# Variances with columns on partitions, one parameter array, later zero fills and another order of POOL's transfers, in an audio tower with a recurrence and a graph layer

## The chip, the cores and the metric

The kernel runs on one core of one Trainium2 chip. The metric is the device time of one execution in microseconds (us); lower is better. PE is the matrix engine (TensorE), PEld its weight loads, DVE the vector engine, ACT the scalar engine, POOL the GpSimd engine, SP the engine that only issues transfers.

## The reference

Three layers follow each other on x of shape (16, 750, 64), all in fp32 (helpers and argument lists left out):

```python
# 1. convolution over time, no padding, 16 taps: (16, 735, 64); then h = layernorm(y)
w_eff = cos(phases) * w_real - sin(phases) * w_imag
# 2. two recurrent layers of width 128 over 735 steps
for l in range(2):
    h_t = tanh(h_{t-1} @ A[l].T + x_t @ B[l].T + b)        # 735 dependent steps
    x = layernorm(x + hs @ C[l].T + c + x @ D[l].T + d) * ln_w[l] + ln_b[l]
y = x @ out_W.T + out_b                                     # and a residual, and a layernorm
# 3. graph attention over 262144 edges (+ self loops), 4 heads of 4
e = leaky_relu(a_src[src] + a_dst[dst]); alpha = segment_softmax(e, dst)
agg = segment_sum(h[src] * alpha, dst) + b_gat
scores = layernorm(agg).mean(heads); w = softmax(top_2(scores)) # gates of 4 experts
out = sum_e gate_e * (gelu(x @ W1[e] + b1[e]) @ W2[e] + b2[e])
```

## The kernel before

The work has four stages. **Setup:** SP loads the edges and x, ACT issues 27 small loads of the parameters (L660-L661, one semaphore `s_par` for all), SP fills `starts` and `states` with zeros in 28 transfers of 1024 KB (L443-L450), and DVE packs the edges into sort keys, waits for all parameters (L1085) and folds the weights. **Pipeline:** `for i in range(FIRST, LAST + 1)`, i from -2 to 50, 16 slots j each. A chunk is 16 time steps, 256 columns (W); 46 chunks pass through the stages `conv`, `n0`, `l0`, `m0`, `l1`, `m1`, `out`, `gat`, each some iterations after the last. In a slot PE does one recurrent step of each layer (`step`, L1543, 128x16 outputs) and then one piece of the rest (`fillers`): a tap of the convolution (L1626), the mixing products (L1589, L1590, L1602, L1603), the variances (`variance`, L1557, slots 1, 3, 4, 6) and the spreads of the inverse roots (`spread`, L1569, slots 10 to 13). An fp32 product stands in the trace as two passes, each a weight load and a matmul; counts "x" are passes. After slot 6 DVE makes all four inverse roots of an iteration at once (`roots`, slot 7: 14 linked operations on 256 columns, L1188 to L1200), and PE's first spread waits for them.

**Beside the pipeline** runs one long side program, cut into steps: the sorting of the keys (DVE, with turns through PE and ACT), then eight searches (`line` k = 0 to 7, with picks on PE), then four window counts (L966-L975), then the places of all nodes (`place`, L1012), and further counts 4 to 7. A hand-made table gives out the steps: `PHASES` is what comes, `QUOTA` how many DVE steps each slot takes, `SETUP_STEPS` how many are done before the parameters are waited for. What is left after i = 50 runs at once behind the loop. **Transfers by POOL:** 184 gathers of key windows (L591, eight groups of 23) and 92 scatters of node rows (L601), in program order; group 4 waits for the first window count, the scatters for `place`. After the last scatter comes `first_rows` (L606) and then the **edge loop** (L612-L619): 67 rounds of 16 gathers, with DVE scanning behind them and PE and ACT doing the experts of 46 chunks beside it. A **tail** merges lanes, gates the experts and stores.

Of the kernel before, what the change touches and what calls it, by code (L numbers as in the profile page):

```python
# [5 lines left out]
def audio_tower_program(nc, x_t, conv_wr, conv_wi, phases, in_w, in_b, a_w, b_w, b_b, c_w, c_b, d_w, d_b,  # L6
                        ln_w, ln_b, out_w, out_b, w_gat, att_src, att_dst, b_gat, gamma, beta,
                        w1, b1, w2, b2, edges, out):
# [19 lines left out]
    P = 128  # L28
    B, T, C, H = 16, 735, 64, 128
    TAPS = 16  # L30
# [5 lines left out]
    STEPS = 16  # L36
# [33 lines left out]
    with ctx:  # L70
# [18 lines left out]
        RING = sb("ring", [P, 24 * W])  # L89
        ring_at = [0]  # L90

        def in_ring(n):
            part = RING[:, ring_at[0] * W:(ring_at[0] + n) * W].rearrange("p (k c) -> p k c", c=W)
            ring_at[0] += n
            assert ring_at[0] <= 24
            return part
# [3 lines left out]
        Z, sq, nw = in_ring(2), in_ring(4), in_ring(4)  # L100
# [29 lines left out]

        wr = sb("wr", [P, TAPS // 2, P])
        wi = sb("wi", [P, TAPS // 2, C])
        ph = sb("ph", [P, TAPS // 2])
# [3 lines left out]
        aw, bw, cw, dw = [sb(n, [P, 2, H]) for n in ("aw", "bw", "cw", "dw")]  # L137
        bd0 = sb("bd0", [P, 2, H])
        cols = sb("cols", [P, 24])
        outw = sb("outw", [P, P])  # L140
        wgat = sb("wgat", [P, F])
        wg = sb("wg", [P, ROW])
        att_t = sb("att_t", [P, 2, F])
        vecs = sb("vecs", [P, 5, F])
        w1s = sb("w1s", [P, EXPERTS, H])
        w2s = sb("w2s", [P, EXPERTS, C])
        b2row = sb("b2row", [1, EXPERTS * C])
# [7 lines left out]
        select = sb("select", [P, 4, P])  # L155
# [87 lines left out]
        IN_B, C_B, D_B, LN_W, LN_B, OUT_B, B1, B_B, Z_B = 0, 1, 3, 5, 7, 9, 10, 14, 16  # L243
        ATT_S, ATT_D, BGAT, GAMMA, BETA = range(5)

        s_par = sem("params_loaded")
        s_edge = sem("edges_loaded")
        s_x = [sem(f"x_loaded{k}") for k in range(2)]
# [96 lines left out]
        NPAR = 27  # L345
        ZEROED = (HEADS + ST) * 16
        CONSTS = 13
# [42 lines left out]
        QUOTA = [1, 1, 1, 1, 1, 1, 1, 0, 0, 0, 1, 1, 1, 0, 1, 1]  # L390
        SETUP_STEPS = 18
# [44 lines left out]
        def _(sp):  # L436
            sp.dma_start(raw, edges).then_inc(s_edge, 16)
            sp.dma_start(XT[0:C, :], x_t).then_inc(s_x[0], 16)
            sp.dma_start(XT[C:P, 0:XC - B], x_t[:, B:XC]).then_inc(s_x[1], 16)

            sp.wait_ge(s_init, 3)
            zero = starts_d.rearrange("(p n) h -> p (n h)", p=P)
# [84 lines left out]
        def _(pool):  # L527
# [6 lines left out]
            link.did(pool.memset(select[:, :, :], 0.0))  # L534
# [15 lines left out]
            for k in range(4):  # L550
                pool.wait_ge(s_const, 5)
# [1172 lines left out]
```

## Time and profile before

| | us |
|---|---|
| median of 3 runs | 3435.6 (3431.7 to 3438.74) |
| profiled execution, time | 3453.17 |
| profiled execution, span | 3451.4 |
| PE busy | 2168.3 (63%) |
| DVE busy | 1568.6 (45%) |
| ACT busy | 827.2 (24%) |
| POOL busy | 1516.6 (44%) |
| mean granted TensorE clock | 0.584 of full speed |

The stages by the trace: setup from 0 to 134.7, the pipeline to 1741.7, POOL's last scatters to 1819.3, the edge loop to about 3250, the tail to 3451.4. Busy shares are means over stages with different limits, so each stage is read by itself. The granted clock is 1.00 (2.4 GHz) or 0.50 (1.2 GHz) at any moment; a value between is a mean over a stretch.

### The profile page before, as it was taken

The page shows a single profiled execution, that of the slowest core. Times are in us where ns is not written, and L with a number is a line of the kernel's source. Part 1 is how long each engine was busy: PE and PEld are TensorE (multiplying, and loading weights), DVE is VectorE, ACT ScalarE, POOL GpSimd, SP SyncE. Part 2 cuts the span into 40 slices and gives each one's busy share as a digit, 9 for nine tenths or more (in the row PEclk, how much of TensorE's full clock was granted, in tenths as well). Part 3 has the DMA queues.
Part 4 walks back from the last instruction along what each step waited for, and adds up shares of the span by engine and source line. Part 5 has one row for each costly group of instructions (what it writes and reads, how often), then busy time and mean ns, then how long its engine had stood idle before and what let it go on. Part 6 is the DMA issues. An engine that isn't in the chain of part 4 may idle for free.

```text
span 3451.4 us, 30294 instructions
## 1 busy us (share of the span) xinstructions
PE 2168.3 (63%) x7804; PEld 1593.5 (46%) x7804; DVE 1568.6 (45%) x4557; ACT 827.2 (24%) x2506; POOL 1516.6 (44%) x1472
## 2 busy tenths in 40 slices
PE   0289999999999999899815777777777740000000
PEld 0167777777777777677503444444444420000000
DVE  3586565566755343434412333333333333333477
ACT  0023333333333322333202333323332310000000
POOL 1000000000000353005777777777777777777784
PEclk9856676666765655665555555555555555555555
DMA  9300000000000000000001111111111111111321
GB/s 335 133 1 1 1 2 1 2 1 1 2 1 26 6 9 7 2 1 10 12 5 25 30 31 31 31 30 30 30 30 30 30 28 18 20 18 18 119 64 30
DMA packets 127259, 104.03 MB, mean 30 GB/s; under 512 B 77281, under 2 KB 116097, under 8 KB 122305
## 3 DMA queue, kind: packets, MB, share of 16 engines
q1 hardware_dynamic: 69727, 72.80, 6.6%
q0 software_dynamic: 46288, 16.33, 5.5%
q10 hardware_dynamic: 11154, 13.76, 1.1%
q8 instruction: 49, 0.80, 0.1%
q14 instruction: 41, 0.34, 0.0%
HBM read 41.25 MB, written 61.57 MB: 30 GB/s over the span
## 4 chain that ended last, share of the span: by engine, by line
PE 34%; POOL 24%; DVE 16%; issue 10%; DMA 10%; ACTq 2%; ACT 2%; DVEq 0%; POOLq 0%; SPq 0%
POOL gathered L617 17%; PE bank L1543 10%; DMA gathered<-node_rows,ix_st 9%; PE bank L1569 5%; PE bank L1557 4%; PE bank L1626 4%; POOL ends L627 4%; POOL starts L601 3%; ACTq L661 2%; PE bank L1590 2%; PE bank L1602 1%; PE bank L1533 1%; PE bank L1589 1%; PE bank L1535 1%; PE bank L1580 1%
## 5 line engine op out<-in xcount | busy, mean ns | idle before, releaser
L617 POOL DMA_INDIRECT gathered<-node_rows,ix_st x1072 | 1085.6, 1013 | 341.3 <-issue 304.5
L1543 PEld LDWEIGHTS bank<-ring,aw 128*128 128x128 f32 x2940 | 642.7, 275 | 144.0 <-issue 55.2
L680 ACT ACTIVATE ring<-bank,cols 128x16 f32<-128x16 f32 x1472 | 380.2, 274 | 985.5 <-PE bank L1543 958.4
L1543 PE MATMUL bank<-ring,aw 128*128 128x16 f32 x2940 | 575.5, 311 | 10.1 <-ACT ring L680 8.7
L581 POOL DMA_INDIRECT keys_a<-keys,lane_at x1 | 1.2, 1167 | 1056.8 <-DMA keys<-keys_b 1056.8
L1279 DVE TENSOR_TENSOR sc_e<-gathered,fil 128x32 f32<-128x32 f32 x134 | 29.1, 217 | 846.0 <-DMA gathered<-node_rows,ix_st 846.0
L1651 PE MATMUL bank<-XT,w1s 128*128 x368 | 217.5, 695 | 260.0 <-ACT area L754 260.0
L591 POOL DMA_INDIRECT area<-keys,line x184 | 199.2, 1083 | 413.1 <-DVE area L968 208.8
L1626 PE MATMUL bank<-XT,wr 128*128 128x256 f32 x736 | 300.9, 501 | 4.5 <-issue 4.5
L1665 PE MATMUL bank<-ident,lane_mg 128*128 128x128 f32 x8 | 2.1, 441 | 442.4 <-DVE lane_mg L1322 442.4
L1656 PE MATMUL bank<-w2s,area 128*128 128x64 f32 x736 | 253.2, 448 | 29.5 <-ACT area L754 29.5
L1569 PE MATMUL bank<-ring,select 128*128 128x256 f32 x368 | 198.0, 637 | 108.6 <-DVE ring L1200 108.1
L1651 PEld LDWEIGHTS bank<-XT,w1s 128*128 128x128 f32 x368 | 94.6, 318 | 359.4 <-ACT area L754 359.4
L1658 PE MATMUL bank<-b2row,ones 1*128 1x64 f32 x736 | 252.2, 444 | 0.0
L1656 PEld LDWEIGHTS bank<-w2s,area 128*128 128x128 f32 x736 | 184.3, 311 | 100.3 <-issue 62.4
L1665 PEld LDWEIGHTS bank<-ident,lane_mg 128*128 128x128 f32 x8 | 1.8, 327 | 442.6 <-DVE lane_mg L1322 442.6
L1658 PEld LDWEIGHTS bank<-b2row,ones 1*128 1x128 f32 x736 | 183.1, 308 | 43.4
L736 ACT ACTIVATE pex<-arg 128x64 f32<-128x64 f32 x134 | 34.3, 256 | 644.7 <-DVE arg L1290 644.7
L1626 PEld LDWEIGHTS bank<-XT,wr 128*128 128x128 f32 x736 | 144.8, 234 | 58.7 <-issue 48.5
L1557 PE MATMUL bank<-ring,mean 128*32 128x256 f32 x368 | 166.2, 547 | 7.4 <-ACT ring L710 1.0
L1569 PEld LDWEIGHTS bank<-ring,select 128*128 128x128 f32 x368 | 89.3, 294 | 126.3 <-DVE ring L1200 123.7
L627 POOL DMA_INDIRECT ends<-states,place x92 | 123.5, 1343 | 35.2 <-issue 27.7
(377 smaller groups left out, 3128.0 us busy)
## 6 DMA issues: line engine op xcount, KB each, us to landing
states<-lane_src SPq DMA_DIRECT2D x24, 1024.0 KB, 29.1
gathered<-node_rows,ix_st POOLq DMA_INDIRECT x1072, 2.4
states<-dump SPq DMA_DIRECT2D x136, 96.0 KB, 2.0
experts_out<-area ACTq DMA_DIRECT2D x47, 256.0 KB, 2.3
XT<-experts_out SPq DMA_DIRECT2D x3, 2944.0 KB, 10.1
starts<-lane_src SPq DMA_DIRECT2D x4, 1024.0 KB, 39.4
XT<-in_x_t SPq DMA_DIRECT2D x1, 3000.0 KB, 22.5
XT<-in_x_t SPq DMA_DIRECT2D x1, 2996.0 KB, 36.4
```

The lines of the kernel that those rows point to most:

```text
L591: pool.indirect_dma_start(win[:, k % 4, n, :], None, keys_lines, bass.IndirectOffsetOnAxis(ap=line[:, k, n:n + 1], axis=0), bounds_check=l ...
L601: pool.indirect_dma_start(starts_d, bass.IndirectOffsetOnAxis(ap=place[:, 0, b:b + 1], axis=0), rows[:, b, HEADS + F:ROW], None, bounds_ch ...
L617: pool.indirect_dma_start(G[:, k, u, :], None, table, bass.IndirectOffsetOnAxis(ap=ix_st[:, k, u:u + 1], axis=0), bounds_check=last_node, ...
L627: pool.indirect_dma_start(ends[:, b, :], None, states_d, bass.IndirectOffsetOnAxis(ap=place[:, 1, b:b + 1], axis=0), bounds_check=last_pla ...
L680: act.activation(hs[l][:, c % 3, j * B:(j + 1) * B], bank[l][:, j * B:(j + 1) * B], ACT.Tanh, bias=cols[:, B_B + l:B_B + l + 1]).then_inc( ...
L1543: mm(at[:, j * B:(j + 1) * B], aw[:, l, :], before_, start=False, stop=True, skip_group_check=True)\
L1557: mm(bank[5][32 * k:32 * k + 32, 0:W], sums[:, 0:32], sq[:, k, :], start=True, stop=True)\
L1569: mm(to, select[:, k, :], nw[:, 3, :], start=True, stop=True).then_inc(s_rb[k], 1)
L1626: last = mm(bank[2][:, 0:W], wr[:, tap, :], XT[:, c * W + 2 * tap * B:c * W + 2 * tap * B + W], start=(tap == 0), stop=(tap == TAPS // 2 - 1))
L1651: mm(bank[e][:, 0:W], w1s[:, e, :], XT[:, ds(c * W, W)], start=True, stop=True).then_inc(s_hidp, 1)
L1656: mm(bank[4 + q][:, e * C:(e + 1) * C], hid[:, e, q * P:(q + 1) * P], w2s[:, e, :], start=True, stop=False)
L1658: last = mm(bank[4 + q][:, e * C:(e + 1) * C], ones[0:1, :], b2row[:, e * C:(e + 1) * C], start=False, stop=True)
```

## The change

- The 26 parameters come as one array `params` (128 x 3320), laid out by the host, in two transfers on ACT's queue; x comes in three parts of both halves (`X_PARTS`), each waited for by the convolution's first chunk that reads it. Two copies of the weights (`in_w`, `out_w`) go to DVE, one clearing of `w1s` falls away, and POOL's `select` matrices fall away.
- SP's 28 zero fills wait for the end of the first chunk of layer 0 (`s_h[0]`).
- A variance becomes two matmuls per chunk that take the squares as weights and one column of `sums` as the moving operand, so that the 256 sums lie on 128 partitions in two columns. The four variances of an iteration fill `bank[5][:, 0:8]`, and `roots` works on 8 columns instead of 256. A spread becomes two matmuls of 128 columns, with a root column broadcast as the weights and `ident` moving. Spreads and norms move from slots 10 to 13 to slots 11 to 14.
- `QUOTA` goes from 13 to 10 steps an iteration, `SETUP_STEPS` from 18 to 12.
- POOL does groups 0 to 3 of the windows, then 60 scatters, then groups 4 to 7, then 32 scatters.

```diff
-        QUOTA = [1, 1, 1, 1, 1, 1, 1, 0, 0, 0, 1, 1, 1, 0, 1, 1]
-        SETUP_STEPS = 18
+        QUOTA = [1, 0, 1, 1, 1, 0, 1, 0, 0, 1, 1, 0, 1, 0, 1, 1]
+        SETUP_STEPS = 12
...
             sp.wait_ge(s_init, 3)
+            sp.wait_ge(s_h[0], STEPS)
             zero = starts_d.rearrange("(p n) h -> p (n h)", p=P)
...
-            for k in range(8):
+            def windows(k):
+
                 pool.wait_ge(s_line, k + 1)
                 if k >= 4:
                     pool.wait_ge(s_post, k - 3)
...
-            pool.wait_ge(s_place, 1)
-            pool.wait_ge(s_zst, ZEROED)
-            for b in range(NB):
+            def start_of(b):
+
                 if b % 2 == 0:
                     pool.wait_ge(s_rows, b // 2 + 1)
...
+            for k in range(4):
+                windows(k)
+            pool.wait_ge(s_place, 1)
+            pool.wait_ge(s_zst, ZEROED)
+            for b in range(60):
+                start_of(b)
+            for k in range(4, 8):
+                windows(k)
+            for b in range(60, NB):
+                start_of(b)
...
-            for dst, src in loads:
-                act.dma_start(dst, src).then_inc(s_par, 16)
+            act.dma_start(PAR[:, 0:CONV_N], params[:, 0:CONV_N]).then_inc(s_par[0], 16)
+            act.dma_start(PAR[:, CONV_N:PAR_N], params[:, CONV_N:PAR_N]).then_inc(s_par[1], 16)
...
-                link(dve.tensor_scalar(X0, bank[5][:, 0:W], EPS, None, ALU.add))
+                link(dve.tensor_scalar(X0, bank[5][:, 0:8], EPS, None, ALU.add))
...
-                    if j in (10, 11, 12, 13):
-                        normed((1, 0, 2, 3)[j - 10], i)
+                    if j in (11, 12, 13, 14):
+                        normed((1, 0, 2, 3)[j - 11], i)
...
-                mm(bank[5][32 * k:32 * k + 32, 0:W], sums[:, 0:32], sq[:, k, :], start=True, stop=True)\
-                    .then_inc(s_var[k], 1)
+                for q in range(2):
+                    last = mm(bank[5][:, 2 * k + q:2 * k + q + 1], sq[:, k, q * P:(q + 1) * P], sums[:, 0:1],
+                              start=True, stop=True)
+                last.then_inc(s_var[k], 1)
...
-                mm(to, select[:, k, :], nw[:, 3, :], start=True, stop=True).then_inc(s_rb[k], 1)
+                for q in range(2):
+                    last = mm(to[:, q * P:(q + 1) * P], nw[:, 3, 2 * k + q:2 * k + q + 1].to_broadcast([P, P]), ident[:, :],
+                              start=True, stop=True)
+                last.then_inc(s_rb[k], 1)
```

**PE, slots 1 to 4 of an iteration in which all stages run, before** (L1590 ends a mixing product, L1557 are the first three variances, L1543 the recurrent steps, L1602 and L1603 the second mixing product, L1626 taps of the convolution):

```order
L1590 MATMUL bank<-ring,bd 128x256
L1557 MATMUL bank<-ring,mean 32x256
L1543 MATMUL bank<-ring,aw 128x16 x4
L1557 MATMUL bank<-ring,mean 32x256
L1602 MATMUL bank<-ring,cw 128x256
L1603 MATMUL bank<-ring,dw 128x256
L1626 MATMUL bank<-XT,wr 128x256
L1543 MATMUL bank<-ring,aw 128x16 x2
L1557 MATMUL bank<-ring,mean 32x256
```

The same slots of the changed kernel (L1595, L1558, L1607, L1608 and L1635 are the same operations):

```order
L1595 MATMUL bank<-ring,bd 128x256
L1558 MATMUL bank<-mean,ring 128x1 x2
L1543 MATMUL bank<-ring,params 128x16 x4
L1558 MATMUL bank<-mean,ring 128x1 x2
L1607 MATMUL bank<-ring,params 128x256
L1608 MATMUL bank<-ring,params 128x256
L1635 MATMUL bank<-XT,wr 128x256
L1543 MATMUL bank<-ring,params 128x16 x2
L1558 MATMUL bank<-mean,ring 128x1 x2
```

Each variance has become two matmuls with one column; their weights are the squares.

**DVE, where the places are computed, before.** The row L1012 stands between the norms of iteration i = 45 (L1219 is the norm of slot 10, L1200 the last step of the roots):

```order
L1195 TENSOR_TENSOR ring<-ring 128x256
L1196 TENSOR_TENSOR ring<-ring 128x256
L1197 TENSOR_SCALAR ring<-ring 128x256
L1200 TENSOR_TENSOR ring<-ring 128x256
L1219 TENSOR_TENSOR ring<-ring,bank 128x256
L1012 TENSOR_TENSOR place<-px,miss 128x184
L1017 TENSOR_LOAD rounds_i
L1017 ISA x2
L1018 TENSOR_SCALAR dfl_i<-keys_b 128x1
```

In the changed kernel L1227 is the pipeline's last norm, of i = 49; L954 follows on the keys, L965 to L974 are the window counts:

```order
L1200 TENSOR_TENSOR nw<-nw 128x8
L937 TENSOR_TENSOR line<-counted,line_f 128x23
L947 TENSOR_SCALAR lane_src<-keys_a 128x2048
L950 TENSOR_SCALAR keys_b<-keys_a 128x2048
L1227 TENSOR_TENSOR XT<-XT,bank 64x256
L953 MEMSET keys_a 128x1
L954 TENSOR_TENSOR keys_a<-keys_b 128x2047
L958 TENSOR_SCALAR ix_st<-lane_src 128x8 x2
L965 TENSOR_SCALAR area<-area 128x736
```

and the places come later still:

```order
L1001 SCALAR_TENSOR_TENSOR pr<-pq,lanes,px 128x184
L1004 TENSOR_SCALAR pr<-pr 128x184
L1006 TENSOR_TENSOR pq<-pq,pr 128x184
L1008 SCALAR_TENSOR_TENSOR px<-pq,lanes,px 128x184
L1011 TENSOR_TENSOR place<-px,miss 128x184
L1016 TENSOR_LOAD rounds_i
L1016 ISA x2
```

All four window counts and the places have moved behind the last norm of the pipeline.

**POOL, its transfers between the pipeline and the edge loop**, of before with - and of the changed kernel with + (L591 and L599 are window gathers, L601 and L607 scatters, L581 and L589 the load of the lanes' keys, L606 and L623 `first_rows`):

```order
-L581 DMA keys_a<-keys,lane_at 128x2048
-L591 DMA area<-keys,line 128x32 x184
-L601 DMA starts<-rows,place 262144x4 x92
-L606 DMA first_rows<-node_rows,first_u 128x24
+L589 DMA keys_a<-keys,lane_at 128x2048
+L599 DMA area<-keys,line 128x32 x92
+L607 DMA starts<-rows,place 262144x4 x60
+L599 DMA area<-keys,line 128x32 x92
+L607 DMA starts<-rows,place 262144x4 x32
+L623 DMA first_rows<-node_rows,first_u 128x24
```

As many transfers as before, but the second half of the gathers stands behind 60 scatters that wait for the places.

## Rows read from the trace of the kernel before

**Rows 1.** The page: granted clock of TensorE in 40 equal slices, tenths.

```profile
PEclk9856676666765655665555555555555555555555
```

**Rows 2.** Timeline of DVE, start: start, us, line, op, shapes, [idle <-releaser].

```profile
29.51 1.29 DVE L834 TENSOR_SCALAR keys_b<-keys_a,turn_sgn 128x2048 f32<-128x2048 f32 x1
...
116.41 0.17 DVE L1086 TENSOR_SCALAR trig<-ph 128x8 f32<-128x8 f32 x1 [78.42 <-DMA vecs<-in_beta]
...
134.78 2.36 DVE L842 TENSOR_TENSOR keys_b<-keys_a 128x1024 f32<-128x1024 f32 x2
```

**Rows 3.** The page's DMA issues: count, KB each, us to landing.

```profile
states<-lane_src SPq DMA_DIRECT2D x24, 1024.0 KB, 29.1
...
XT<-in_x_t SPq DMA_DIRECT2D x1, 2996.0 KB, 36.4
```

**Rows 4.** Timeline of PE, the pipeline's first iterations.

```profile
173.42 1.22 PE L1533 MATMUL bank<-ring,bd 64*128 64x256 f32 x2 [4.02 <-DVE ring L1213]
...
193.81 1.22 PE L1569 MATMUL bank<-ring,select 128*128 128x256 f32 x2 [6.62 <-DVE ring L1200]
```

**Rows 5.** Windows: length, PE, PEld, DVE, ACT, POOL busy, PEclk, DMA share, GB/s.

```profile
412.20:439.20 27.00, 25.90 (x143) 20.06 (x142) 12.31 (x23) 13.53 (x48) 0.00 (x0) 0.90 0.01 2
...
714.00:715.00 1.00, 1.00 (x4) 0.39 (x4) 0.00 (x0) 0.32 (x2) 0.00 (x0) 0.76 0.00 0
...
1568.90:1605.60 36.70, 36.58 (x116) 28.11 (x115) 17.11 (x35) 10.93 (x40) 21.45 (x21) 0.50 0.06 10
...
222.30:1605.60 1383.30, 1303.87 (x5347) 995.13 (x5347) 749.43 (x1236) 466.68 (x1728) 128.04 (x114) 0.65 0.02 4
```

**Rows 6.** Lines of PE in 222.3:1605.6, then in 1636.3:1742, L1569 with its idle time.

```profile
L1569 PE MATMUL bank<-ring,select 128*128 128x256 f32 x330 | 175.5, 630 | 60.5 <-DVE ring L1200 60.0
...
L1569 PE MATMUL bank<-ring,select 128*128 128x256 f32 x22 | 13.0, 702 | 17.3 <-DVE ring L1200 17.3
```

**Rows 7.** Timeline of PE, second variance of a chunk and what follows.

```profile
708.57 1.06 PE L1557 MATMUL bank<-ring,mean 128*32 128x256 f32 x2
...
709.56 1.22 PE L1602 MATMUL bank<-ring,cw 128*128 128x256 f32 x2
```

**Rows 8.** Timeline of PE in the setup: matmuls of one column.

```profile
125.47 0.99 PE L1482 MATMUL bank<-cols,dw 128*128 128x1 f32 x4
...
126.32 0.99 PE L1482 MATMUL bank<-cols,mean 128*128 128x1 f32 x4
```

**Rows 9.** Timeline of DVE: two linked steps of the setup, first and last of roots.

```profile
117.31 0.17 DVE L1093 TENSOR_SCALAR trig<-trig 128x16 f32<-128x16 f32 x1
...
117.52 0.18 DVE L1094 TENSOR_TENSOR trig<-trig 128x16 f32<-128x16 f32 x1
...
162.26 0.42 DVE L1188 TENSOR_SCALAR ring<-bank 128x256 f32<-128x256 f32 x1
...
167.70 0.42 DVE L1200 TENSOR_TENSOR ring<-ring 128x256 f32<-128x256 f32 x1
```

**Rows 10.** Timeline of POOL between the pipeline's end and the edge loop.

```profile
1578.00 0.99 POOL L591 DMA_INDIRECT area<-keys,line  x1 [208.80 <-DVE area L968]
...
1699.79 1.02 POOL L601 DMA_INDIRECT starts<-rows,place  x1 [0.30 <-issue]
...
1820.64 1.01 POOL L617 DMA_INDIRECT gathered<-node_rows,ix_st  x1 [0.30 <-issue]
```

**Rows 11.** Timeline of SP near the pipeline's end.

```profile
1716.76 27.70 SPq L464 DMA_DIRECT2D node_rows<-rows  x16
```

**Rows 12.** Timeline of DVE near the pipeline's end.

```profile
1573.40 2.29 DVE L955 TENSOR_TENSOR keys_a<-keys_b 128x2047 f32<-128x2047 int32 x1
...
1575.75 0.53 DVE L966 TENSOR_SCALAR area<-area 128x736 int32<-128x736 int32 x1
...
1578.23 0.18 DVE L975 SCALAR_TENSOR_TENSOR lo<-line,counted 128x23 f32<-128x23 uint32 x1
...
1741.25 0.42 DVE L1227 TENSOR_TENSOR XT<-XT,bank 64x256 f32<-64x256 f32 x1 [1.31 <-PE bank L1569]
```

More of the change, by code:

```diff
@@ L129, in audio_tower_program @@
         IX = sb("lane_src", [P, RL + PER], u32)
+        PAR_N = sum(n for _, n in PARAMS)
+        PAR = sb("params", [P, PAR_N])
+        par, par_at = {}, 0
+        for name, n in PARAMS:
+            par[name] = PAR[:, par_at:par_at + n]
+            par_at += n
+        CONV_N = 1032
         wr = sb("wr", [P, TAPS // 2, P])
-        wi = sb("wi", [P, TAPS // 2, C])
-        ph = sb("ph", [P, TAPS // 2])
+        wr_in = par["conv_wr"].rearrange("p (k c) -> p k c", c=C)
+        wi = par["conv_wi"].rearrange("p (k c) -> p k c", c=C)
+        ph = par["phases"]
         trig = sb("trig", [P, 4, TAPS // 2])
@@ L549, in _ @@
                                         fill=BIG, base=P - B, pattern=[[0, 1]], channel_multiplier=-1))
-            for k in range(4):
-                pool.wait_ge(s_const, 5)
-                last = pool.affine_select(out=select[:, k, :], in_=select[:, k, :], compare_op=ALU.not_equal, fill=1.0,
-                                          base=-32 * k, pattern=[[0, P]], channel_multiplier=1)
-            link.did(last)
             pool.memset(ends[:, :, 0:S5], 0.0).then_inc(s_init, 1)
@@ L1135, in _ @@
                               op=ALU.subtract).then_inc(s_weff, 1)
-            for k, v in ((0, ATT_S), (1, ATT_D)):
-                did(dve.tensor_tensor(out=att_t[C:P, k, :], in0=wgat[C:P, :], in1=vecs[C:P, v, :], op=ALU.mult))
+            for k, v in ((0, "att_src"), (1, "att_dst")):
+                did(dve.tensor_tensor(out=att_t[C:P, k, :], in0=wgat[C:P, :], in1=par[v][C:P, :], op=ALU.mult))
             did(dve.tensor_scalar(wg[C:P, HEADS:HEADS + F], wgat[C:P, :], 1.0, None, ALU.mult))
@@ L1685, in taps, with everywhere, below @@
     def taps(w):
-        return w.transpose(1, 2, 0).reshape(64, 8, 2, 64).transpose(2, 0, 1, 3).reshape(P, 8, 64)
+        return w.transpose(1, 2, 0).reshape(64, 8, 2, 64).transpose(2, 0, 1, 3).reshape(P, 512)
     def turned(w):
-        return w.transpose(2, 0, 1)
+        return w.transpose(2, 0, 1).reshape(P, 256)
+    def everywhere(v):
+        return np.broadcast_to(v.reshape(1, -1), (P, v.size))
+    def below(w):
+        return np.concatenate([np.zeros((64, w.shape[1]), w.dtype), w])
```

169 lines of the change are left out of this document (80 added, 89 removed).

## The prediction

> **What bounds the kernel now.** I read the clock row of the page first, then the timelines stage by stage, then the windows. The clock row [rows 1] shows TensorE near its upper level only at the start, about .6 in the pipeline's first half and .50 from there on. In the setup DVE is what all wait for: its 12th sorting step (L834) ends at 30.80 and its 18th soon after, and then it stands for 78.42 us on the last small parameter, until 116.41 [rows 2]. The granted work behind that is short: 134.78 − 116.41 = 18.4 us to the first step that belongs to the loop. In the pipeline PE is the bound: between 222.3 and 1605.6 it is busy for 1303.87 of 1383.30 us [rows 5], and the only wait of size is the one for the roots before the first spread, 60.0 us [rows 6]. The 42 chunks in it take 32.94 us each. Behind the pipeline POOL is the bound: its window gathers started at 1578.00, while the last norm ended at 1741.67 [rows 12], its scatters ran from 1699.79, and the first gather of the edge loop went out at 1820.64 [rows 10], 78.97 us behind the last norm. The edge loop and the tail are not touched.
>
> The profiled execution took 3453.2 us for a span of 3451.4, and the median of the runs is 17.6 lower. I sum against the profiled one and take 17 off at the end.
>
> **Setup: −84.** Twenty-seven transfers become two, and the 28 zero fills, each of which took 29.1 us to land, no longer stand beside them [rows 3]. DVE can go on at the end of the 12th step, 30.80, if the parameters are there; if they share the transfer engines with x until it has landed, at 1.9 + 36.4 = 38.3 [rows 2, 3]. I take 34 for 116.41, −82, with bounds −86 and −78. The folding behind it keeps its 18.4 us. The first two iterations wait for nothing but their own chain. In it the roots are 14 linked operations: 162.26 to 168.12, 5.9 us for 256 columns; two linked operations on 16 columns stand .21 apart, so 14 of them on 8 columns take 2.9 [rows 9]. That is −3.0, and one more sorting step ahead of the norm takes 1.2 back. Sum −84. The next stall, 6.62 us in front of the first spread of i = 0 [rows 4], goes for the same reason but for what the later slot leaves: −5.
>
> **Pipeline, 42 chunks: +60.** Three terms.
>
> *The stall.* The wait is 60.0 us over 42 chunks. The roots end 3 us earlier and the spreads come one slot later, so PE no longer waits: −60 at the clock as it was [rows 6].
>
> *PE's own work.* A variance before is one product of 256 columns with 32 columns of weights, .99 us from start to start [rows 7]. After, it is four passes of one column, each behind a load of 128 columns. The nearest rows are the setup's one-column matmuls: 125.47 to 126.32, .85 us for four passes [rows 8]. Four variances make −.14 × 4 = −.56 us per chunk of that. But those rows stand at the upper level, rows 7 at the lower, and a pass of one column hides nothing of the load behind it, where one of 256 did. I take 0, with bounds of ±.5 us per chunk (±21 us in all). A spread has 256 columns either way. *The Trainium skill ("TensorE: Matmul & The Clock Gate", section "LDWEIGHTS (loading the stationary operand)") says that a load costs by its columns, about 1/1.2 ns each, and not by its rows. By that four loads take .43 us in place of the .99 of rows 7, an estimate from the page; the term would be −.56 × 4 × 42 = −94 and the whole sum +54. Rows 8 don't agree: .21 us per pass is twice that figure.*
>
> *The clock.* This is the large one. A chunk at the lower level takes 36.70 us at a mean clock of .50; one at .90 takes 27.00 [rows 5]. So each us at the upper level gives back (36.7 − 27.0) / (.8 × 27.0) = .45 us. At .65, .30 of the stretch, 415 us or 9.9 per chunk, stood at the upper level. In the trace the clock rises 37 times between 222 and 1640, the one at 714 (.76 in that microsecond [rows 5]) being typical: PE had run the second variance and the second mixing product without a pause [rows 7]. In 24 of the 37 the run that came just before held a variance's 256 columns. The changed kernel has one column there, in four passes made of loads. So I count 13 rises as sure, and take 17, some of the 24 surviving. Each lasts longer than before, since the roots' wait, which stood ahead of the falls, is gone: 14 us instead of 415 / 37 = 11.2. That is 238 us, 5.7 per chunk. A chunk at the lower level has no wait even now (36.58 busy of 36.70 [rows 5]); with 0 to 1 us for loads that are no longer hidden I take 37.4. The waits, 60 us, lie in the fast chunks, so without them each us at the upper level gives .45 + 60 / 415 = .6. 37.4 − 5.7 × .6 = 34.0, against 32.94: +44, and with 15 rises (5.0 per chunk, 34.4) +61. With as few as 13 rises it is +78. I take +60, in which the end of the wait is contained, not added.
>
> **End of the pipeline: −7.** The waits for the roots there are 17.3 us [rows 6]; of the last two chunks, which have nothing else to do, only 3 each goes, in all −14.6. Side steps that used to be done by then lie in it now, at DVE's price some +8.
>
> **POOL behind the pipeline: +184.** The steps per iteration go from 13 to 10, so the searches end only at the pipeline's end, and the keys, all four window counts and the places run behind the last norm. From it: L955 and its neighbours 2.29 + .3; four window counts of 1578.23 + .18 − 1575.75 = 2.66, 10.6 [rows 12]; small steps .5; a transfer of 3.3 and the steps to the places 3.3, both estimates from their counterparts in the pipeline. Places 20 us behind the last norm. Groups 0 to 3 are done long before, but all 92 scatters and the second 92 gathers are still to come, for the order puts 60 scatters ahead of group 4. A gather takes (1699.79 − 1578.00) / 92 = 1.324, and the 92 scatters with `first_rows` 1820.64 − 1699.79 = 120.85 [rows 10]. So 20 + 121.8 + 120.9 = 262.7 in place of 78.97, +184. Nothing hides them; PE and DVE have only the row stores, whose 27.70 us [rows 11] lie under the last 32 scatters (41 us). POOL's 184 transfers can't start before the places, and the order of DVE's rows puts these behind L1227, so only the 20 could come out shorter. The late zero fills (from about 120 us on) end long before the places, cost nothing there, and load the transfer engines while the pipeline uses almost none (share .02 [rows 5]).
>
> **Sum:** −84 − 5 + 60 − 7 + 184 = +148, 3601 on the profiled execution, 3585 on the median.
>
> **Rivals.**
> 1. *The clock stays as it was.* The loads keep PE as active as the 256 columns did. Against it: 24 of 37 rises had these columns in them. Then the pipeline gives its −60 and the sum is +28: 3464.
> 2. *The clock stays up: faster.* In rows 5 the chunk at .90 shows that PE can hold the upper level through most of a chunk, and the only waits of size in a chunk are the roots'. Without them falls may fail to come. If 42 chunks take 29.9 to 28.0 us, the pipeline gives −125 to −210 and the sum is −37 to −122: 3399 to 3314. It decides for faster once the pipeline gives over 88, a chunk under 30.85. *The Trainium skill (same page, section "Why this matters for your kernels") warns of idle gaps between bursts of matmuls as what drops the clock, and this rival is that rule; rows 6 bear it out in that gaps of 1.4 us stand in each chunk, while the stretch at .50 in rows 5 has PE busy for 36.58 of 36.70 and speaks against it.*
> 3. *The clock hardly rises.* If the variances were in every rise, the 42 chunks take 37.4 to 38.7: +188 to +242, sum 276 to 330, 3712 to 3766.
> 4. *The change doesn't do what it says in the setup.* The parameters land behind x and more: DVE waits to 60. Setup −56 instead of −84, sum +176: 3613, inside the range.
>
> **How the numbers follow.** The forecast has .60 (its rival 4 in it), rival 1 .15, rival 2 .14, rival 3 .10. The forecast's own range by the bounds of setup (±4), loads (±21) and rises (±30) is 3545 to 3640. Against the 2 in 10 that may be left out, I leave out rival 2 and the far half of rival 3: 3460 to 3720. A measurement of this kernel can tell about 0.2%, 7 us, from no change. Faster .14 (rival 2), same .02 (a gap between rivals 1 and 2), slower .84.
>
> **What would show it.** Setup: the first trig step of DVE at 31 to 38, the first product of i = 0 (173.42 before [rows 4]) near 90. Pipeline: no idle time before the spreads, a chunk of about 34, a granted clock below .65 between the same chunks. POOL: first scatter 20 us behind the last norm, first gather of the edge loop 263 behind it. The prediction is wrong if the granted clock goes up (then rival 2), or if the scatters start inside the pipeline.

## The result and the profile after

The changed kernel takes 3554.75 us in the median of 4 runs (3505.54 to 3583.25), against 3437.17 us for the kernel before (3431.7 to 3443.39): ratio 1.0265, 95% interval 1.0148 to 1.0382. The ratio is of the two quickest runs (mean 3528.4 us), since the other two, over 1.5% above the quickest, count as slow; by the medians it is 1.034. So the change is slower, clear of noise, but the interval doesn't settle whether by more than 2%. The forecast was 3585 with a range of 3460 to 3720. The profiled execution took 3551.24 us with a span of 3549.2, 97.8 more than before.

One correction ahead of all: the text before the prediction and the prediction say that `QUOTA` went from 13 steps to 10. The ones in the old line add up to 12. No term of the sum was worked out from that number. In the expectations below "13 steps" means the old line, which gives 12.

The page of the changed kernel, busy tenths of PE and granted clock in 40 slices (before: [rows 1]):

```profile
PE   2999999999999999995001777777677750000000
...
PEclk8555555756555555755555555555555555555555
```

PE is busy at nine tenths from the second slice on, but its clock falls to the lower level (.50) in the second slice and comes up only here and there. The setup, timeline of DVE (before: [rows 2]) and of PE:

```profile
29.08 1.29 DVE L833 TENSOR_SCALAR keys_b<-keys_a,turn_sgn 128x2048 f32<-128x2048 f32 x1
30.28 0.17 DVE L1086 TENSOR_SCALAR trig<-params 128x8 f32<-128x8 f32 x1
```

```profile
84.53 1.22 PE L1533 MATMUL bank<-ring,bd 64*128 64x256 f32 x2 [5.16 <-DVE ring L1213]
```

DVE doesn't wait for the parameters at all: the 12th sorting step ends at 30.37 and the first trig step (L1086, now from `params`) has started at 30.28. The first product of i = 0 stands at 84.53, at 173.42 before [rows 4]. The pipeline, windows of the same 42 chunks and of one chunk wholly at the lower level (before: [rows 5]):

```profile
126.00:1532.50 1406.50, 1392.70 (x5859) 1223.33 (x5859) 589.87 (x1175) 474.07 (x1728) 106.42 (x93) 0.57 0.05 19
1044.80:1080.60 35.80, 35.68 (x131) 31.28 (x130) 16.25 (x30) 10.93 (x40) 0.00 (x0) 0.50 0.00 1
```

The stretch grew from 1383.30 to 1406.50 us, while the mean clock fell from .65 to .57. A chunk at .50 in which PE has no work of the side program takes 35.80 us, 36.70 before. The trace has 13 stays at the upper level in the 42 chunks with 187.7 us in all; before, 36 with 417.1. A variance and what follows it, timeline of PE (before: [rows 7]):

```profile
912.45 1.01 PE L1558 MATMUL bank<-mean,ring 128*128 128x1 f32 x4
913.32 1.99 PE L1543 MATMUL bank<-ring,params 128*128 128x16 f32 x8
```

Four passes take 913.32 − 912.45 = .87 us, at the lower level, where the old form took .99. Behind the pipeline, timelines of DVE and POOL (before: [rows 10, 12]):

```profile
1666.38 0.42 DVE L1227 TENSOR_TENSOR XT<-XT,bank 64x256 f32<-64x256 f32 x1
...
1666.96 2.29 DVE L954 TENSOR_TENSOR keys_a<-keys_b 128x2047 f32<-128x2047 int32 x1
...
1669.31 0.53 DVE L965 TENSOR_SCALAR area<-area 128x736 int32<-128x736 int32 x1
...
1685.68 0.35 DVE L1011 TENSOR_TENSOR place<-px,miss 128x184 uint32<-128x184 f32 x1
```

```profile
1686.31 1.01 POOL L607 DMA_INDIRECT starts<-rows,place  x1 [158.67 <-DVE place L1011]
```

```profile
1925.14 1.05 POOL L623 DMA_INDIRECT first_rows<-node_rows,first_u  x1 [0.30 <-issue]
1926.50 1.01 POOL L634 DMA_INDIRECT gathered<-node_rows,ix_st  x1 [0.31 <-issue]
```

The last norm ends at 1666.80, the places (L1011) at 1686.03, 19.2 us later; POOL had waited 158.67 us for them. The first gather of the edge loop goes out at 1926.50, 259.7 us behind the last norm, 78.97 before. So the span changes by stages like this: 84.53 − 173.42 = −88.9 to the first product, −7.4 in i = 0 and 1, +23.2 in the 42 chunks, −1.8 in the end of the pipeline, +180.7 behind it, and −8.1 from the first edge gather to the end. The last has no cause that I can name: the part took 1622.7 us in this profile, 1630.8 before, and 1628 to 1634 in the twelve other runs.

### The profile page after: what moved, and what is told of

It is laid out like the page before. It is cut to its first block, busy times and chain, and to the rows that moved or that the text cites. A ratio compares the mean times of both kernels' runs of the same rounds, so it can differ in the third digit from the quotient of the medians.

```text
span 3549.2 us, 31751 instructions
## 1 busy us (share of the span) xinstructions
PE 2261.4 (64%) x8540; PEld 1845.7 (52%) x8540; DVE 1412.7 (40%) x4558; ACT 834.9 (24%) x2506; POOL 1505.6 (42%) x1467
## 4 chain that ended last, share of the span: by engine, by line
PE 42%; POOL 25%; DVE 11%; issue 10%; DMA 9%; ACT 2%; POOLq 0%; DVEq 0%; SPq 0%
POOL gathered L634 16%; PE bank L1543 12%; PE bank L1635 9%; DMA gathered<-node_rows,ix_st 8%; PE bank L1572 5%; PE bank L1558 4%; POOL ends L644 3%; POOL area L599 3%; POOL starts L607 3%; PE bank L1533 1%; PE bank L1595 1%; PE bank L1607 1%; PE bank L1535 1%; PE bank L1594 1%; PE bank L1502 1%
## 5 line engine op out<-in xcount | busy, mean ns | idle before, releaser
L1543 PEld LDWEIGHTS bank<-ring,params 128*128 128x128 f32 x2940 | 703.4, 304 | 107.8 <-issue 26.7
L1543 PE MATMUL bank<-ring,params 128*128 128x16 f32 x2940 | 618.9, 327 | 9.8 <-ACT ring L679 8.4
L589 POOL DMA_INDIRECT keys_a<-keys,lane_at x1 | 1.2, 1170 | 1206.6 <-DMA keys<-keys_b 1206.6
L1635 PE MATMUL bank<-XT,wr 128*128 128x256 f32 x736 | 395.5, 640 | 4.6 <-issue 4.6
L1660 PE MATMUL bank<-XT,params 128*128 x368 | 217.4, 695 | 215.5 <-ACT area L753 215.5
L599 POOL DMA_INDIRECT area<-keys,line x184 | 197.4, 1073 | 213.9 <-DVE line L937 159.1
L1665 PE MATMUL bank<-params,area 128*128 128x64 f32 x736 | 253.2, 448 | 29.5 <-ACT area L753 29.5
L1667 PE MATMUL bank<-params,ones 1*128 1x64 f32 x736 | 252.1, 444 | 0.0
L1665 PEld LDWEIGHTS bank<-params,area 128*128 128x128 f32 x736 | 184.3, 311 | 100.4 <-issue 62.5
L1572 PE MATMUL bank<-ident,nw 128*128 128x128 f32 x736 | 201.8, 424 | 22.7 <-DVE nw L1200 22.7
L1667 PEld LDWEIGHTS bank<-params,ones 1*128 1x128 f32 x736 | 183.0, 306 | 43.3
L1635 PEld LDWEIGHTS bank<-XT,wr 128*128 128x128 f32 x736 | 187.8, 303 | 14.2 <-issue 4.7
L1558 PEld LDWEIGHTS bank<-mean,ring 128*128 128x128 f32 x736 | 157.0, 296 | 39.5 <-issue 25.4
L1572 PEld LDWEIGHTS bank<-ident,nw 128*128 128x128 f32 x736 | 162.3, 304 | 23.2 <-DVE nw L1200 23.2
```

The costliest lines, as they stand in the source:

```text
L599: pool.indirect_dma_start(win[:, k % 4, n, :], None, keys_lines, bass.IndirectOffsetOnAxis(ap=line[:, k, n:n + 1], axis=0), bounds_check=l ...
L1543: mm(at[:, j * B:(j + 1) * B], aw[:, l, :], before_, start=False, stop=True, skip_group_check=True)\
L1558: last = mm(bank[5][:, 2 * k + q:2 * k + q + 1], sq[:, k, q * P:(q + 1) * P], sums[:, 0:1], start=True, stop=True)
L1572: last = mm(to[:, q * P:(q + 1) * P], nw[:, 3, 2 * k + q:2 * k + q + 1].to_broadcast([P, P]), ident[:, :], start=True, stop=True)
L1635: last = mm(bank[2][:, 0:W], wr[:, tap, :], XT[:, c * W + 2 * tap * B:c * W + 2 * tap * B + W], start=(tap == 0), stop=(tap == TAPS // 2 - 1))
L1660: mm(bank[e][:, 0:W], w1s[:, e, :], XT[:, ds(c * W, W)], start=True, stop=True).then_inc(s_hidp, 1)
```

## The experiments

Line numbers shift by a few lines from kernel to kernel. Each ratio is to the kernel before as it ran in the same comparison (medians 3443.62 to 3454.04 us there, 3437.17 above); it can differ in the third digit from the quotient of two medians. Theory: the loss is POOL's chain, pushed behind the pipeline by fewer steps an iteration, and the clock, which lost what the variances' 256 columns gave it. Rivals: the new order of POOL alone costs; the wait for the roots is what dropped the clock.

**1. The old order of POOL.**

```diff
-            for k in range(4):
+            for k in range(8):
                 windows(k)
...
-            for b in range(60):
+            for b in range(NB):
                 start_of(b)
-            for k in range(4, 8):
-                windows(k)
-            for b in range(60, NB):
-                start_of(b)
```

> The changed kernel with POOL's old order alone (all eight groups of gathers, then all 92 scatters). Theory: the 181 us behind the pipeline come from the places and the window counts being late (10 steps an iteration), so the order is worth little here: group 4 starts at the first window count, some 5 us behind the last norm instead of at the places 19 us behind it, and the first gather of the edge loop comes 247 us behind the last norm instead of 260 (-13, some 3540 us). Rival: the order of POOL is what costs; then putting it back gives most of the 181 back (3375 us). Pipeline as in the changed kernel, a chunk near 33.5 us.

Measured: 3556.48 us, ratio to the kernel before 1.0265 (1.0183 to 1.0347). Timeline of POOL, start of group 4 and first edge gather:

```profile
1688.66 1.00 POOL L599 DMA_INDIRECT area<-keys,line  x1 [144.03 <-DVE area L963]
```

```profile
1930.10 1.01 POOL L630 DMA_INDIRECT gathered<-node_rows,ix_st  x1 [0.30 <-issue]
```

The last norm ended at 1683.90, so group 4 started 4.8 us behind it and the edge loop 246.2 us: 13.5 less than in the changed kernel, as expected. Its 42 chunks happened to take 22 us longer (1428.6, with 160.5 us at the upper level), which hides the gain in the time. With the places this late the new order costs 13.5 us, not the 181.

**2. The old quota, new order of POOL.**

```diff
-        QUOTA = [1, 0, 1, 1, 1, 0, 1, 0, 0, 1, 1, 0, 1, 0, 1, 1]
+        QUOTA = [1, 1, 1, 1, 1, 1, 1, 0, 0, 0, 1, 1, 1, 0, 1, 1]
```

> The changed kernel with the old 13 steps an iteration alone (12 steps in the setup stay). The places then fall inside the pipeline, some 65 us before its last norm, and 60 scatters (78 us) run from there, then 92 gathers (122), then 32 scatters (42): the first edge gather 177 us behind the last norm instead of 260, so -83, some 3470 us. Rival (order alone costs): no change by the quota, 3555. If three more DVE steps an iteration delay PE, the pipeline (1582 us from the first product of i = 0 to the last norm) gets longer; I expect under 10 us of that.

Measured: 3468.55 us in the median against 3454.04 for the kernel before, but the ten runs spread over 4% (3371.69 to 3506.49), so the trace (of a run of 3445.77) says more than the time. Timelines of POOL, then of DVE:

```profile
1569.36 1.02 POOL L607 DMA_INDIRECT starts<-rows,place  x1 [262.94 <-DVE place L1011]
```

```profile
1809.74 1.01 POOL L634 DMA_INDIRECT gathered<-node_rows,ix_st  x1 [0.30 <-issue]
```

```profile
1677.68 0.55 DVE L965 TENSOR_SCALAR area<-area 128x736 int32<-128x736 int32 x1 [83.15 <-DMA area<-keys,line]
...
1681.34 0.42 DVE L1227 TENSOR_TENSOR XT<-XT,bank 64x256 f32<-64x256 f32 x1 [0.41 <-PE bank L1572]
...
1707.82 0.55 DVE L965 TENSOR_SCALAR area<-area 128x736 int32<-128x736 int32 x1 [25.84 <-DMA area<-keys,line]
...
1789.38 0.42 DVE L1227 TENSOR_TENSOR XT<-XT,bank 64x256 f32<-64x256 f32 x1 [1.31 <-PE bank L1572]
```

From the first scatter to the first edge gather it is POOL's chain, 240.4 us, as in the changed kernel, but it starts at 1569.36 instead of 1686.31. What I had not seen: DVE reaches the window counts of groups 4 to 7 while the pipeline still runs, and these groups stand behind 60 scatters. DVE takes its instructions in order here: it waits 83.15 us for group 4 and 24.6 to 27.2 for each of the next three, and the norms of the last chunks stand behind these waits. The last norm ends at 1789.80, 123 us later than in the changed kernel, and the edge loop starts 20 us behind it, not 177. That the median came out next to the 3470 expected is luck. The new order of POOL and the old quota don't go together.

**3. Old quota and old order.** Both edits at once; `SETUP_STEPS` stays at 12.

> Both put back: 13 steps an iteration and the old order of POOL. First edge gather 94 us behind the last norm (79 before, plus half an iteration because the setup did six steps fewer), so -166 against the changed kernel: some 3388 us, faster than the kernel before. Against the run with the old quota alone it tells what the new order costs where the places are early: 83 us.

Measured: 3396.15 us, ratio .9847 (.9792 to .9902). The last norm and the first edge gather:

```profile
1645.07 0.42 DVE L1223 TENSOR_TENSOR XT<-XT,bank 64x256 f32<-64x256 f32 x1 [1.31 <-PE bank L1568]
```

```profile
1743.62 1.01 POOL L630 DMA_INDIRECT gathered<-node_rows,ix_st  x1 [0.30 <-issue]
```

98.1 us behind the last norm, 94 expected, 259.7 in the changed kernel. The quota and the order together are worth 162 of the 181 us. With them put back the rest of the change is a gain of 1.5%, clear of noise.

**4. Wide variances.** Both matmuls of a variance move 128 columns of the constant instead of one. `COL` gives the results their places, so that the next variance writes over the columns that nobody reads.

```diff
-                    last = mm(bank[5][:, 2 * k + q:2 * k + q + 1], sq[:, k, q * P:(q + 1) * P], sums[:, 0:1],
+                    last = mm(bank[5][:, COL[k] + q:COL[k] + q + 128], sq[:, k, q * P:(q + 1) * P], sums[:, 0:128],
```

> The changed kernel with each variance matmul 128 columns wide in place of one: the same weights (the squares), sums[:, 0:128] as the moving operand, so 512 columns in the four passes as before the change; the 127 further results are written over by the next variance or read by nobody. Theory: the moving columns of the variance are what the clock's rises hung on, so they come back: over 30 rises in the 42 chunks instead of 13, near 400 us at the upper level instead of 188, a chunk near 31 us instead of 33.5 (-105, some 3450 us). Rival A: the rises went with the change of slots or the end of the wait for the roots: rises stay near 13, time 3550 or, by the extra columns, some 10 us more. Rival B: without the wait for the roots the clock, once up, stays up: well over 500 us at the upper level, a chunk under 30, below 3400.

Measured: 3057.96 us, ratio .8847 (.8800 to .8894). The page's clock row, and the windows of the 42 chunks and of one chunk wholly at the upper level:

```profile
PEclk9589999999998855555555555555555555555555
```

```profile
126.70:1044.00 917.30, 882.13 (x5858) 781.51 (x5858) 587.45 (x1174) 449.77 (x1729) 98.63 (x86) 0.93 0.08 29
736.00:755.60 19.60, 18.95 (x130) 16.98 (x130) 16.19 (x30) 10.15 (x41) 0.00 (x0) 1.00 0.01 2
```

917.30 us instead of 1406.50, at a clock of .93, 797.8 us of it at the upper level. A chunk takes 19.6 us there. My own theory expected 31 us a chunk; what happened is what rival B forecast, and by far: with 128 columns in each variance pass and no wait for the roots the clock stays up. But a variance moves as many columns here as the old form did (four passes of 128 against two of 256), and that stood at .65. So the columns are not the whole of it: see experiments 7 and 9.

**5. Wide variances, old quota, old order of POOL.**

> Wide variances, 13 steps an iteration and the old order of POOL together. In the run with wide variances the first edge gather went out 260 us behind the last norm. With the places and the window counts inside the pipeline it is POOL's own chain of 92 gathers (122 us) and 93 transfers (121 us) from the first window count, which I place 105 us ahead of the last norm in a pipeline of 22 to 25 us per chunk: 138 us behind the last norm, -122, some 2936 us. If DVE, with 13 steps in 22 us, becomes a bound of the chunks, a chunk grows by up to 1.5 us (+63) and the time is near 3000.

Measured: 2953.72 us, ratio .8562 (.8501 to .8624), the fastest kernel of all. The window of the 42 chunks, and POOL at group 4 and at the first edge gather:

```profile
124.70:1100.90 976.20, 935.46 (x6007) 822.38 (x6007) 624.91 (x1238) 450.60 (x1729) 115.31 (x103) 0.89 0.08 29
```

```profile
1088.79 0.99 POOL L599 DMA_INDIRECT area<-keys,line  x1 [128.16 <-DVE area L963]
```

```profile
1329.55 1.01 POOL L630 DMA_INDIRECT gathered<-node_rows,ix_st  x1 [0.30 <-issue]
```

The chain from group 4 takes 240.8 us and starts 143 us ahead of the last norm (1232.0), not 105, so the edge loop starts 97.6 us behind it instead of 138. A chunk takes 23.2 us instead of 21.8, 59 us in all, within the 63 that I had set as the bound. The reason that I had given for it, DVE as a bound, isn't shown: PE stood idle for 40.7 us in place of 35.2, while its time at the lower level grew from 119.5 to 218.5 us.

**6. Half as wide.** As 4, with 64 columns.

> The changed kernel with variance matmuls 64 columns wide: half of the columns that the kernel before had in them. If the moving columns of the variances set the clock, the time lies between the changed kernel and the one with 128 columns (3555 and 3058), with a clock share between .57 and .93 in the pipeline: I expect 3250 and some 500 us at the upper level. If any width above one does it (say the one-column form itself is what hurts), it is 3060; if only the full width does, 3540.

Measured: 3244.24 us, ratio .9408 (.9303 to .9513). The window:

```profile
124.70:1198.20 1073.50, 1046.31 (x5858) 923.96 (x5858) 587.62 (x1174) 457.25 (x1729) 98.65 (x86) 0.78 0.07 25
```

Clock .78, 599.4 us at the upper level, where some 500 was expected: with 1, 64 and 128 columns in a pass, .57, .78 and .93. Each step in width moved the clock, as expected.

**7. The kernel before, spreads and norms one slot later.**

```diff
-                if j in (10, 11, 12, 13):
-                    spread((1, 0, 2, 3)[j - 10], i)
+                if j in (11, 12, 13, 14):
+                    spread((1, 0, 2, 3)[j - 11], i)
```

> The kernel before with its spreads and norms moved from slots 10 to 13 to slots 11 to 14, nothing else: variances of 256 columns stay, and most of the 60 us of waiting for the roots goes. If it was the wait that dropped the clock in the kernel before, the clock stays up as with wide variances: the 42 chunks take under 1150 us instead of 1383, the time is below 3230. If the wait only cost its own time, the 42 chunks take 1320 to 1340 and the time is 3390. If PE's density beside it (32-column weights against four loads of 128) matters too, something between.

Measured: 3388.98 us, ratio .9832 (.9761 to .9903). The window, and the wait for the roots in it:

```profile
220.30:1537.00 1316.70, 1248.59 (x5347) 960.69 (x5347) 746.00 (x1234) 465.98 (x1728) 122.88 (x110) 0.67 0.02 4
```

```profile
L1569 PE MATMUL bank<-ring,select 128*128 128x256 f32 x330 | 173.6, 624 | 47.7 <-DVE ring L1200 46.6 <-DVE ring L1213 0.7
```

The 42 chunks are 66.6 us shorter, but the wait went down only from 60.0 to 46.6 [rows 6]. So most of the gain isn't the wait's own time, and the run can't tell what no wait at all would do. Where the clock falls says more. In the kernel before, the first spread, which waits for the roots, is in slot 10, and 28 of the 37 falls in the 42 chunks lie in slots 10 and 11. Here that spread is in slot 11, and 22 of the 33 falls lie there: most falls moved with the wait.

**8. Early zero fills.** SP's new wait is left out.

```diff
-            sp.wait_ge(s_h[0], STEPS)
```

> The changed kernel without the later start of the zero fills: SP issues its 28 fills straight behind x again. The parameters are 1.7 MB in two transfers on ACT's queue, issued at the start, and the fills stand behind x on SP's queue: they share the engines with 28 MB. Theory (fewer and larger parameter transfers are what frees the setup): the first trig step of DVE moves from 30.3 by under 5 us, the time stays at 3555. Rival (the fills are what delayed the parameters): it moves towards the 116 us of before, the time grows by up to 80 us.

Measured: 3564.05 us, ratio 1.0355 (1.0263 to 1.0446). Timeline of DVE:

```profile
30.04 0.16 DVE L1085 TENSOR_SCALAR trig<-params 128x8 f32<-128x8 f32 x1
```

The trig step stands at 30.04. The late fills do nothing for the setup. By elimination the two transfers in place of 27 do it, for it was the last of the 27 that DVE waited for before [rows 2]; no run tried them alone.

**9. Wide variances, spreads and norms in the old slots.** As 4, with the spreads and norms in slots 10 to 13.

> The kernel with variances 128 columns wide, its spreads and norms put back to slots 10 to 13. The roots are 8 columns and end 3 us earlier than before the change, so some wait comes back in fast chunks: three slots of 1.3 us lie between them and the first spread, up to 1 us of waiting per chunk. Theory (moving columns alone decide the clock): 3058 us plus at most 42 for the waits themselves, clock near .93 in the pipeline. Rival (the wait in each chunk is what drops the clock, and wide variances only show it once the wait is gone): the clock falls again, the 42 chunks take over 1150 us instead of 917 and the time is above 3290.

Measured: 3227.42 us, ratio .9353 (.9309 to .9397). The window, and the spreads' line in it:

```profile
126.20:1211.00 1084.80, 1056.81 (x5859) 916.35 (x5859) 586.66 (x1176) 452.86 (x1729) 100.18 (x88) 0.78 0.07 25
```

```profile
L1574 PE MATMUL bank<-ident,nw 128*128 128x128 f32 x660 | 110.7, 291 | 2.0 <-DVE ring L1213 0.6
```

Neither side had it. The clock fell to .78, but not by the wait: PE waited 2.0 us for the spreads in all 42 chunks, and it stood idle for 28.0 us in all, less than the 35.2 of experiment 4. The clock rose 41 times, about once a chunk, and 36 of its 40 falls lie in slots 0 and 1. The last slots of one chunk, timeline of PE, and the windows of the fall:

```profile
733.38 0.68 PE L1574 MATMUL bank<-ident,nw 128*128 128x128 f32 x4
733.90 1.28 PE L1543 MATMUL bank<-ring,params 128*128 128x16 f32 x8
735.31 0.70 PE L1533 MATMUL bank<-ring,bd 64*128 64x256 f32 x2
```

```profile
735.00:736.00 1.00, 0.86 (x5) 0.43 (x4) 0.97 (x2) 0.48 (x2) 0.00 (x0) 1.00 0.00 0
736.00:737.00 1.00, 1.00 (x8) 0.95 (x8) 0.96 (x2) 0.27 (x1) 0.00 (x0) 0.96 0.00 0
737.00:738.00 1.00, 1.00 (x4) 0.82 (x5) 1.00 (x2) 0.27 (x1) 0.00 (x0) 0.50 0.00 0
```

Between 733.90 and 735.31 only the recurrent steps run (slots 14 and 15, 16 columns each), and at 736.92 the clock falls. In experiment 4 the last spread is followed by one such slot, not two (timeline of PE; the clock stays up through it):

```profile
733.97 0.69 PE L1574 MATMUL bank<-ident,nw 128*128 128x128 f32 x4
...
734.86 0.69 PE L1574 MATMUL bank<-ident,nw 128*128 128x128 f32 x4
...
736.05 0.70 PE L1533 MATMUL bank<-ring,bd 64*128 64x256 f32 x2
```

**10. More weights in the old variance.** The kernel before, with 128, 32, 64 and 32 columns of weights.

```diff
-                mm(bank[5][32 * k:32 * k + 32, 0:W], sums[:, 0:32], sq[:, k, :], start=True, stop=True)\
+                at, wide = ROW_OF[k]
+                mm(bank[5][32 * at:32 * at + wide, 0:W], sums[:, 0:wide], sq[:, k, :], start=True, stop=True)\
```

> The kernel before with its variances' weights wider where the rows of the bank allow it: 128, 32, 64 and 32 columns of the constant in place of 32 four times (mean 64), the rows above the first 32 being written over by the next variance; 256 moving columns as before, same results. Rival to 'moving columns alone': what counts is how much of the array works, and the old variance of 32 weight columns filled a quarter of it. Then the clock gains: the 42 chunks take under 1330 us instead of 1383 and the time is 3390 or less. If only moving columns count, the clock does as before and the time is 3440 (loads of more columns add under .2 us a chunk).

Measured: 3445.83 us, ratio .9975 (.9943 to 1.0007). The window:

```profile
218.40:1582.30 1363.90, 1282.09 (x5346) 1002.48 (x5346) 750.29 (x1236) 466.99 (x1728) 123.83 (x111) 0.66 0.02 4
```

Clock .66 against .65 [rows 5]: the rival doesn't hold, as far as twice the mean width can tell.

**11. The kernel before with fewer steps.** QUOTA and SETUP_STEPS of the changed kernel.

> The kernel before with the changed kernel's QUOTA (10 steps an iteration) and SETUP_STEPS (12), nothing else. Theory: this alone carries the loss behind the pipeline: places 19 us behind the last norm, group 4 of the gathers (POOL's old order) 5 us behind it, first edge gather 248 us behind it instead of 79, so +169; fewer DVE steps beside PE change the pipeline by under 20 us: 3605 us. Rival (the loss needs the new order): under +20, 3460.

Measured: 3646.18 us, ratio 1.0561 (1.0513 to 1.0609). Group 4, the last norm and the places, the first edge gather:

```profile
1765.91 0.99 POOL L591 DMA_INDIRECT area<-keys,line  x1 [150.05 <-DVE area L968]
```

```profile
1760.73 0.42 DVE L1227 TENSOR_TENSOR XT<-XT,bank 64x256 f32<-64x256 f32 x1
...
1780.27 0.35 DVE L1012 TENSOR_TENSOR place<-px,miss 128x184 uint32<-128x184 f32 x1
```

```profile
2006.85 1.01 POOL L617 DMA_INDIRECT gathered<-node_rows,ix_st  x1 [0.30 <-issue]
```

The edge loop starts 245.7 us behind the last norm (1761.15), where 248 was expected. The two numbers alone carry 167 of the 181 us lost behind the pipeline; the other 14 are the new order (experiment 1). The time is 41 more than expected. Of that, 19 is a later last norm, and 17 lies in the base: I had counted from 3436, and the kernel before took 3453.72 in this comparison.

**12. Slot 14 filled.** As 9, with a product in slot 14 that nobody reads, ahead of layer 1's step.

```diff
+                if l == 1 and j == 14:
+                    mm(bank[1][:, W:2 * W], wr[:, 0, :], wr[:, 0:2, :].rearrange("p k c -> p (k c)"), start=True, stop=True)
```

> The run with wide variances and spreads in the old slots 10 to 13, with one more product in slot 14 that nobody reads (256 columns, weights and moving operand both constants of the convolution; it stands in layer 1's step). In that run PE waited for the roots for nothing (2.0 us over 42 chunks) and yet the clock fell once per chunk, just behind slots 14 and 15, in which only the recurrent steps of 16 columns run; with the spreads in slots 11 to 14 only slot 15 is that thin and the clock stayed up. Theory: it is the stretch of two thin slots that drops the clock. Then filling slot 14 brings the clock back: the 42 chunks take 920 to 960 us instead of 1085, of which up to 20 us are the added product's own, and the time is 3060 to 3110. Rival (the place of the spreads themselves, or of the norms and roots, matters): the fill only costs, 3230 to 3260.

Measured: 3124.05 us, ratio .9052 (.9009 to .9094). The window:

```profile
126.30:1120.00 993.70, 963.10 (x5942) 848.83 (x5942) 586.60 (x1176) 453.00 (x1728) 97.38 (x85) 0.88 0.08 27
```

More work made the 42 chunks 91 us shorter: 993.70 instead of 1084.80, clock .88 instead of .78, 18 rises instead of 41. That speaks for the thin stretch and against its rival, but it is 34 us above the upper end expected, and the rest of the way to 917 isn't explained by it.

## Why the prediction came out as it did

**Setup, −84: −88.9.** DVE's start lay at the lower bound, 30.28 for 34: the parameters were there ahead of it. The late fills, which the text named beside the transfers as a reason, have no part (experiment 8).

**First stall, −5: −7.4** over i = 0 and 1.

**POOL behind the pipeline, +184: +180.7.** The places came 19.2 us behind the last norm (20), the first edge gather 259.7 (262.7). Experiments 1 and 11 divide it: 167 by the two numbers that hold the places back, 14 by the order. This term decided the sign.

**The pipeline, +60: +23.2.** The direction was right; here lies the miss of the size. The clock did what was forecast: the +60 is the sum for 15 rises of 14 us, 210 us at the upper level (the 17 rises that the text takes first would give +44), and 13 rises with 187.7 us came. With these in place of the 210 the term would have been +75. What was mis-sized is what a us at the upper level gives back, .45, and .6 with the waits. The .45 compares a chunk of 143 passes with one of 116 [rows 5]: the first held work of the side program, the second didn't. The changed kernel has two chunks of the same 155 passes, one at each level:

```profile
1263.20:1300.60 37.40, 37.28 (x155) 32.55 (x154) 11.42 (x27) 10.93 (x40) 0.00 (x0) 0.50 0.01 1
1442.60:1463.10 20.50, 19.87 (x155) 17.80 (x155) 12.19 (x30) 10.28 (x41) 14.24 (x11) 1.00 0.06 10
```

That is (37.40 − 20.50) / 20.50 = .82, and .22 more over 187.7 us is 41 of the missing 52 us. The other 10 are the chunk at the lower level, 37.4 in the sum. From 1406.50 + .82 × 187.7 = 1560.4 a mean chunk would have taken 37.2 there. That this term came out so near is luck. Without side work the chunk took 35.80, where 36.70 and .7 for loads were taken; the side work, which the sum left out, made up for it.

Of the .9 us from 36.70 to 35.80 the variances give .52, the recurrent steps .47, and the spreads take .14 back (from the starts of PE's passes in one such chunk of each kernel). The first is the −.56 that I had worked out from [rows 7, 8] and put aside because rows 8 "stand at the upper level". They probably don't. The trace has no record of the clock before 141.0 us, and its page counts that as full speed, while .85 us for four passes is what they take at the lower level in the pipeline (.87). At the upper level they take less, timeline of PE:

```profile
1446.25 0.61 PE L1558 MATMUL bank<-mean,ring 128*128 128x1 f32 x4
1446.72 1.36 PE L1543 MATMUL bank<-ring,params 128*128 128x16 f32 x8
```

1446.72 − 1446.25 = .47 us. So the .43 us for four loads that the prediction set beside its sum, and rejected by rows 8, is near the passes at the upper level and half of those at the lower.

**End of the pipeline, −7: −1.8.** From the end of the 42 chunks to the last norm the wait for the roots went from 20.0 to 2.7 us, but searches now lie there: 19 us of PE's work and 9.6 us of waits. **The edge loop and the tail: −8.1,** which no step foresaw. Together the profiled execution came to 3549.2 + 2.0, 50 below the 3601 of the sum, and the median 30 below the forecast. The forecast's own range, 3545 to 3640, isn't what its bounds give (±4, ±21 and ±30 add up to 3530 to 3640); the measured median lies in both.

**Rival 2, the clock stays up,** didn't occur, but it can in this kernel: experiment 4 has it, with no wait and the columns that the change took away. *The Trainium skill ("TensorE: Matmul & The Clock Gate", section "Why this matters for your kernels") warns of idle gaps between matmul bursts. In the kernel before most falls do lie where PE waits for the roots, 1.4 us a chunk [rows 6]. But experiment 9 shows a fall in almost each chunk with hardly a gap (2.0 us of waits for the spreads in 42 chunks), so idle time isn't the only thing behind a fall.*

The clock in the pipeline, by the form of variances, roots and spreads (down) and the slot of the first spread (across):

| | slot 10 | slot 11 |
|---|---|---|
| old form, 256 columns | .65 | .67 |
| new form, 128 columns | .78 | .93 |
| new form, 64 columns | not run | .78 |
| new form, 1 column | not run | .57 |

So the form, the slot and, in the new form, the width all count. What stayed open: whether the old form would hold the clock with no wait at all (experiment 7 kept 46.6 us of it), whether the new form helps by its shorter roots or by more passes, and why a filled slot 14 doesn't bring all back.

**Rival 1's reason,** that the loads keep PE as active as the columns did, fails here: PE is 99% busy in the changed kernel's 42 chunks (1392.70 of 1406.50) and the clock is .57.

## What to carry to other kernels

A rewrite that moves the same work from columns to weight loads can cost the clock though PE is just as busy: look at the granted clock per iteration, and try the wide form, which has no more passes and gave 14% here (3554.75 to 3057.96 us). Before lowering how much of a side program an iteration takes, find the last step on which a queue behind the loop waits, and how long that queue then runs with nothing beside it. When such a queue is reordered, check that the engine that reads its results in order doesn't meet the wait inside the loop.

## What the runs showed of the hardware

- The granted clock went with how many columns a variance pass moved: .57, .78 and .93 in the pipeline with 1, 64 and 128 columns at the same number of passes and loads; weights of 64 instead of 32 columns on average changed nothing (.66 against .65).
- A chunk of 155 passes takes 37.40 us at 1.2 GHz and 20.50 us at 2.4 GHz, a factor of 1.82. Four one-column fp32 passes with their loads take .87 and .47 us.
- In the kernel before the clock fell mostly in the slots of the wait for the roots (28 of 37 falls in slots 10 and 11); in experiment 9, with 2.0 us of that wait in all, mostly behind two slots of 16-column products (36 of 40 falls in slots 0 and 1).
- A product that nobody reads, put into a thin stretch, made the kernel 3% faster (3227 to 3124 us).
- Executions of the changed kernel spread from 3505 to 3583 us with mean clocks of .545 to .530, while the kernel before stayed within 12 us in the same comparison (within 40 in the later ones).
